# Forming the product of the two routing matrices of layer 1 once on the chip, with both instruction lists newly ordered

**Profiler page.** One profiled execution on the slowest core, in us unless ns is written; L12 is line 12 of the kernel. 1 busy time (PEld: TensorE's weight loads), 2 busy tenths in 40 slices (PEclk: granted clock), 3 DMA queues, 4 the chain that ended last, 5 costly groups with the idle time before them and its releaser, 6 DMA issues.

```text
span 814.9 us, 12433 instructions
## 1 busy us (share of the span) xinstructions
PE 656.1 (81%) x3772; PEld 437.7 (54%) x3772; DVE 574.0 (70%) x1805; ACT 292.6 (36%) x673; POOL 216.2 (27%) x224
## 2 busy tenths in 40 slices
PE   4799979899978999867599565899898985499991
PEld 2455545464343443335499333666775552499991
DVE  2928696968799687896455579379878686377773
ACT  3241313135415466532276343224241341144330
POOL 4112010123031050023245610112212337134441
PEclk9899989999989999988599656899999985599996
DMA  9999999000000000000111200000005001111216
GB/s 264 291 202 181 199 212 132 0 1 1 1 1 0 27 15 0 1 1 17 50 53 58 69 0 0 1 1 2 1 1 216 27 18 46 44 52 52 58 55 167
DMA packets 68152, 51.24 MB, mean 63 GB/s; under 512 B 4992, under 2 KB 65468, under 8 KB 67849
## 3 DMA queue, kind: packets, MB, share of 16 engines
q1 hardware_dynamic: 61002, 41.78, 24.8%
q0 software_dynamic: 3520, 7.27, 2.7%
q10 hardware_dynamic: 3583, 1.62, 0.8%
HBM read 21.05 MB, written 29.61 MB: 62 GB/s over the span
## 4 chain that ended last, share of the span: by engine, by line
PE 46%; DVE 33%; issue 6%; POOL 4%; DMA 4%; ACT 3%; DVEq 2%; SPq 1%; ACTq 1%; POOLq 0%
PE pa L1981 6%; PE pa L1059 6%; PE pa L536 5%; PE pa L519 4%; DVE x L704 4%; PE py L551 4%; DVE shifted L744 3%; DVE g L742 3%; PE td L494 3%; PE py L1994 3%; POOL rows L918 3%; PE td L586 3%; DVE bn_st L640 2%; PE py L1070 2%; DVE K L1684 2%
## 5 line engine op out<-in xcount | busy, mean ns | idle before, releaser
L903 POOL TENSOR_TENSOR rstd_x<-var,mhalf 128x4 f32<-128x4 f32 x32 | 33.1, 1035 | 289.3 <-DVE var L647 289.2
L1817 POOL DMA_INDIRECT outputs<-qT,dest x62 | 62.8, 1013 | 98.0 <-DVE dest L1907 83.7
L1981 PE MATMUL pa<-xnT,shifted 128*128 128x128 f32 x652 | 84.7, 286 | 1.5 <-ACT xnT L1941 1.5
L1981 PEld LDWEIGHTS pa<-xnT,shifted 128*128 128x128 f32 x652 | 80.9, 202 | 2.3 <-DVE shifted L1862 2.3
L1059 PE MATMUL pa<-qT,K 128*128 128x512 f32 (+1 forms) x160 | 73.9, 601 | 3.9 <-ACT prob L1196 2.6
L860 ACT ACTIVATE xn_rows<-x,shift_x,rstd_x 128x128 f32<-128x128 f32 x128 | 52.6, 484 | 56.9 <-POOL shift_x L905 56.9
L1196 ACT ACTIVATE prob<-pa,nmax 128x512 f32<-128x512 f32 (+1 forms) x80 | 54.2, 684 | 40.1 <-DVE nmax L1416 39.5
L877 ACT ACTIVATE prob<-pa 128x512 f32<-128x512 f32 (+1 forms) x96 | 50.2, 600 | 50.3 <-PE pa L536 50.3
L742 DVE TENSOR_REDUCE g<-pa 128x8 f32<-128x616 f32 x64 | 50.9, 795 | 16.5 <-PE pa L519 15.7
L1416 DVE TENSOR_REDUCE nmax<-pa 128x1 f32<-128x512 f32 (+1 forms) x80 | 52.3, 686 | 7.0 <-PE pa L1059 6.6
L1994 PE MATMUL py<-shifted,prob 128*128 128x128 f32 x404 | 54.8, 279 | 2.8 <-DVE prob L1896 2.2
(11 more groups left out here) (240 smaller groups left out, 1211.8 us busy)
## 6 DMA issues: line engine op xcount, KB each, us to landing
rows<-no_row SPq DMA_DIRECT2D x2, 10400.0 KB, 95.0
big<-in_big SPq DMA_DIRECT2D x1, 4288.0 KB, 12.9
big<-in_big SPq DMA_DIRECT2D x1, 4112.0 KB, 14.8
qT<-rows SPq DMA_DIRECT2D x60, 65.0 KB, 1.9
prob<-outputs SPq DMA_DIRECT2D x8, 256.0 KB, 3.8
x<-in_x SPq DMA_DIRECT2D x4, 256.0 KB, 8.3
W<-in_W SPq DMA_DIRECT2D x2, 512.0 KB, 3.6
prob<-outputs ACTq DMA_DIRECT2D x4, 256.0 KB, 6.6
```

What stands on the lines that cost most here:

```text
L1817: pool.indirect_dma_start(w.outputs[:, :], bass.IndirectOffsetOnAxis(ap=w.dest[:, place, j:j + 1], axis=0), w.tile_y[:, place, j, :], None ...
L1981: mm = pe.matmul(w.pa[:, bank, i * P:(i + 1) * P], first[:, j, (half * nc + i) * P:(half * nc + i + 1) * P], w.tile_rowsT[:, j * P:(j + 1) ...
```

**Timings so far.**

| | before |
|---|---|
| median of 3 runs | 816.35 us (812.11 to 817.69) |
| profiled execution: time / span | 816.71 / 814.9 us |
| granted TensorE clock, mean | 0.883 |
| TensorE busy | 656.1 us (81%) |
| VectorE busy | 574.0 us (70%) |
| ScalarE busy | 292.6 us (36%) |
| GpSimd busy | 216.2 us (27%) |
| chain that ended last | TensorE 46%, VectorE 33%, issue 6%, GpSimd 4%, DMA 4%, ScalarE 3% |

**Task.**

```python
def _L1_ffn_ref(hidden_states, w_red, wg, w1, b1, w2, b2):
    x = hidden_states.reshape(-1, c)
    red = x @ w_red                       # (2048, 128) @ (128, 16)
    wg_n = wg / jnp.maximum(jnp.linalg.norm(wg, axis=1, keepdims=True), 0.0001)
    logits = red @ wg_n.T                 # (2048, 16) @ (16, 8)
    gates = jax.nn.softmax(logits, axis=1)
    idx = jnp.argmax(gates, axis=1)
    scores = jnp.take_along_axis(gates, idx[:, None], axis=1)
    h = jax.nn.gelu(jnp.einsum('td,edf->etf', x, w1) + b1[:, None, :], approximate=False)
    y = jnp.einsum('etf,efd->etd', h, w2) + b2[:, None, :]
    out = jnp.take_along_axis(y, idx[None, :, None], axis=0)[0]
    out = out * scores
```

**Modification.** The transposed w_red joins that of wg in step I1, and a new piece I3 multiplies the two into w_route (128x8) once. Piece L1 does nothing any more: L2 multiplies the turned rows by w_route. Both lists are new: most words of them have moved by some places, and the dummy products of the C words go from 52 to 95 in ORDER_A and from 25 to 34 in ORDER_C (the sums of n+1 over their C words).

```diff
--- before.py
+++ after.py
@@ -98,22 +98,23 @@
 
 
 ORDER_A = words(
-    "P00 P10 P01 N00 Q00 P11 Q10 P02 S00 P12 S10 N10 Q01 S20 P03 Q11 I00 P13 S30 A00 A10 Q02 A20 I10 S01 I20 A30 S11 "
-    "Q12 C50 J00 J10 S21 Q03 S31 G00 S02 G10 S12 C10 G20 A01 A11 A21 E00 E10 A31 E20 J01 Q13 J11 E30 B00 S22 G01 S32 "
-    "G11 A02 B10 A12 G21 A22 E01 A32 B20 E11 J02 E21 E31 B01 J12 C50 S03 S13 S23 S33 U00 B11 G02 A03 G12 U10 A13 G22 "
-    "A23 A33 U01 V00 U20 V10 E02 C00 C20 J03 B21 V01 X00 U11 X10 E12 J13 X20 X30 X40 X50 E22 Y00 Y10 E32 Y20 G03 B02 "
-    "G13 U21 G23 Z00 E03 U02 Z10 V11 B12 X01 X11 C10 Z20 C80 E13 X21 B22 X31 V02 Z30 U12 E23 X41 L00 X51 L10 E33 L20 "
-    "B03 U22 Y01 B13 L30 V12 B23 C20 X02 U03 X12 U13 V03 R00 U23 V13 Y11 X22 X32 X42 X52 Y02 Y21 X03 Y12 Z01 X13 Y22 "
-    "X23 Z11 X33 X43 X53 Z21 R10 Z02 Y03 Y13 Z12 C80 Z31 Y23 L01 L11 Z22 Z03 Z13 R20 Z32 L02 C40 L12 Z23 L21 K0 L31 "
-    "C20 C20 Z33 L22 L03 K1 L32 L13 K2 R01 R11 L23 R02 L33 R21 R03 K3 ")
+    "P00 P10 P01 Q00 P11 N00 Q10 N10 P02 P12 S00 S10 Q01 P03 S20 Q11 S30 I00 A00 P13 A10 Q02 A20 I10 S01 I20 A30 I30 "
+    "S11 Q12 J00 J10 Q03 S21 S31 C30 G00 S02 G10 S12 G20 A01 A11 A21 E00 E10 A31 Q13 E20 J01 E30 B00 J11 S22 G01 S32 "
+    "G11 A02 G21 A12 B10 A22 E01 A32 B20 E11 J02 E21 E31 B01 C80 J12 S03 S13 G02 S23 C30 S33 B11 A03 U00 G12 U10 A13 "
+    "V00 G22 A23 A33 C10 B21 U01 U20 V10 E02 J03 X00 V01 X10 U11 X20 E12 X30 X40 X50 E22 Y00 J13 Y10 E32 C60 C40 Y20 "
+    "G03 C80 G13 B02 U21 Z00 G23 U02 E03 V11 C70 Z10 X01 X11 B12 B22 X21 Z20 E13 X31 Z30 U12 X41 V02 C30 X51 E23 L00 "
+    "E33 L20 B03 U22 Y01 B13 V12 L30 B23 X02 U03 X12 X22 U13 V03 R00 U23 Y11 X32 X42 V13 X52 Y21 Y02 X03 Y12 Z01 X13 "
+    "Y22 X23 Z11 X33 X43 X53 R10 Y03 Z21 Z02 Y13 Z12 C30 Z31 L01 Y23 C70 Z22 Z03 C30 Z32 Z13 R20 L02 Z23 C70 L21 K0 "
+    "C10 L31 C20 Z33 L22 L03 K1 L32 C40 R01 R11 K2 L23 R02 L33 C10 R03 R21 K3 C60 ")
 ORDER_C = words(
-    "V02 V12 V03 V13 F0 D00 D10 Q00 Q10 D01 D02 D11 H00 D12 Q01 H10 Q02 Q11 M00 D03 H01 M10 Q12 O00 H02 H11 O10 H12 "
-    "F1 G0 C00 M01 E00 C80 D13 M02 E10 E20 E30 M11 B00 M12 B10 O01 O02 W0 O11 S00 G1 S10 E01 C20 O12 E11 G2 S20 Q03 "
-    "Q13 E21 S30 H03 E31 A00 H13 A10 B01 A20 B11 M03 E02 E12 A30 W1 S01 E22 J00 S11 J10 M13 S21 L00 O03 S31 E32 O13 "
-    "A01 G3 B02 E03 L10 E13 A11 A21 A31 E23 T0 B12 W2 J01 S02 E33 B03 B13 S12 S22 W3 S32 S03 S13 S23 R0 J11 A02 A12 "
-    "A22 S33 A32 L01 A03 L11 A13 J02 A23 T1 J12 R1 A33 L02 L12 J03 T2 C30 C10 J13 R2 L03 L13 C50 T3 R3 ")
-
-FILLS_A = {"P0": 1, "P1": 1, "Q0": 1, "Q1": 1, "I1": 1, "I2": 1, "G0": 1, "B0": 1, "U0": 1, "V0": 1, "V1": 1, "Y0": 1, "Z0": 1, "L0": 1, "L1": 1,
+    "V02 V03 V12 V13 F0 D00 D10 D01 D02 Q00 Q10 D03 D11 H00 D12 Q01 H10 Q02 Q11 M00 H01 M10 Q12 O00 H02 H11 O10 F1 "
+    "H12 G0 M01 E00 C00 C20 C10 C30 M02 E10 E20 E30 M11 B00 D13 M12 B10 O01 O02 W0 O11 S00 O12 G1 S10 E01 G2 Q03 E11 "
+    "S20 Q13 E21 S30 H03 E31 H13 A00 B01 A10 A20 C10 B11 M03 E02 E12 A30 W1 E22 S01 J00 S11 C40 M13 J10 S21 O03 L00 "
+    "S31 E32 O13 G3 E03 E13 A01 L10 B02 A11 A21 A31 E23 T0 B12 W2 J01 S02 E33 B03 B13 S12 C20 S22 W3 S32 C10 S03 S13 "
+    "S23 R0 A02 A12 J11 A22 S33 L01 A32 L11 A03 A13 J02 T1 A23 R1 J12 A33 L02 L12 J03 C20 C20 T2 J13 R2 L03 L13 C40 "
+    "T3 C00 R3 ")
+
+FILLS_A = {"P0": 1, "P1": 1, "Q0": 1, "Q1": 1, "I1": 1, "I2": 1, "G0": 1, "B0": 1, "U0": 1, "V0": 1, "V1": 1, "Y0": 1, "Z0": 1, "L0": 1,
            "R1": 1, "K": 1}
 FILLS_C = {"V0": 1, "Q0": 1, "Q1": 1, "H0": 1, "M0": 1, "M1": 1, "G": 1, "W": 1, "L0": 1}
 
@@ -216,6 +217,7 @@
     w.w_red = sb("w_red", [P, 16])
     w.wg = sb("wg", [NE, 16])
     w.wgT = sb("wgT", [16, NE])
+    w.w_route = sb("w_route", [P, NE])
     w.wg_norm = sb("wg_norm", [NE, 18])
     w.sigs = sb("sigs", [32, NE])
     w.gate2 = sb("gate2", [P, NT, NE])
@@ -312,6 +314,7 @@
     w.tile_rows = w.qT[:, 0:2].rearrange("p k n -> p (k n)")[:, 0:UNROLL * RW].rearrange("p (t d) -> p t d", d=RW)
     w.last_y = [w.py[:, 0, 0:P], w.py[:, 1, 0:P], w.td[:, 0:P]]
     w.tile_y, w.tile_rowsT = w.qT[:, 2:4].rearrange("p k (t d) -> p k t d", t=UNROLL), w.xnT[:, 0]
+    w.w_redT = w.V1[0:16, 1].rearrange("r g i d -> r (g i d)")[:, 0:P]
     idle = w.K1[:, :, :, :, :, :].rearrange("p k g c h j -> p (k g c h j)")
     n = NB * NT * S
 
@@ -965,6 +968,10 @@
             pe.wait_ge(w.signed, 1)
             q.open_td()
             q.to_td(w.peT, w.sigs[:, :])
+        elif piece == 3:
+
+            q.open_td()
+            pe.matmul(w.td[:, 0:NE], w.w_redT, w.wgT[:, :], start=True, stop=True).then_inc(s.td_full, 1)
         elif piece == 2:
 
             q.open_ta()
@@ -980,7 +987,8 @@
             mm.then_inc(s.ta_full, 1)
             pe.wait_ge(w.wg_step, 3)
             q.open_td()
-            pe.transpose(w.td[0:16, 0:NE], w.wg[:, :], w.ident[0:NE, 0:NE]).then_inc(s.td_full, 1)
+            pe.transpose(w.td[0:16, 0:NE], w.wg[:, :], w.ident[0:NE, 0:NE])
+            pe.transpose(w.td[0:16, P:2 * P], w.w_red[:, :], w.ident[:, :]).then_inc(s.td_full, 1)
 
     def scores0(k, t):
         if t == 0:
@@ -1100,12 +1108,10 @@
     def logits1(k, piece):
         if piece == 0:
             q.turn_xn(s.xn3_ready, k)
-        elif piece == 1:
-            q.rows_by(w.w_red[:, :], k)
         elif piece == 2:
             q.open_td()
-            pe.wait_ge(s.ta_out, filled(ORDER_A, FILLS_A, "L1", k))
-            q.to_td(w.qT[0:16, k], w.wgT[:, :])
+            pe.wait_ge(s.ta_out, filled(ORDER_A, FILLS_A, "L0", k))
+            q.to_td(w.xnT[:, k], w.w_route[:, :])
 
     def rows1(k, piece):
         if piece == 0:
@@ -1165,7 +1171,7 @@
             act.activation(w.sigs[:, :], w.sigs[:, :], ACT.Sign).then_inc(w.signed, 1)
         elif piece == 1:
             a.empty_ta(w.gate2T[0:NE, :], rows=NE)
-        else:
+        elif piece == 2:
             a.empty_ta(w.gate2T[:, :])
 
     def gates0(k, piece):
@@ -1199,8 +1205,6 @@
     def logits1(k, piece):
         if piece == 0:
             a.empty_ta(w.xnT[:, k])
-        elif piece == 1:
-            a.empty_ta(w.qT[0:16, k], rows=16)
         elif piece == 3:
             a.exp8(k, 6, s.route_shifted, s.route_exped)
 
@@ -1345,9 +1349,14 @@
     def later(k, piece):
         if piece == 2:
             return
+        if piece == 3:
+            d.take_td()
+            d.td_done(dve.tensor_copy(w.w_route[:, :], w.td[:, 0:NE]))
+            return
         if piece:
             d.take_td()
-            d.td_done(dve.tensor_copy(w.wgT[:, :], w.td[0:16, 0:NE]))
+            c.mark(dve.tensor_copy(w.wgT[:, :], w.td[0:16, 0:NE]))
+            d.td_done(dve.tensor_copy(w.w_redT, w.td[0:16, P:2 * P]))
             return
         dve.wait_ge(w.loaded, 16 * N_REST)
         c.link(dve.tensor_tensor(w.wg_norm[:, 0:16], w.wg[:, :], w.wg[:, :], ALU.mult))
```

**Predicted.** Stage A was taken as bounded by TensorE and VectorE in turn, its last stretch by GpSimd's scatters. 816.4 - 3 (product) + 5 (dummy products) - 8 (clock and order) = 810 us, range 799 to 820.

**After the run.** The edit saved 1.4% of the run time.

The changed kernel takes 803.05 us (median of 4 runs, 800.65 to 805.12) against 814.23 us for the kernel before beside it (4 runs, 812.01 to 817.69). The ratio is 0.986, with a 95% interval of 0.983 to 0.989: 11 us or 1.4% faster.

A forecast was written before the change was run, and what follows sets the result against it.

The forecast's parts named there:

- The product taken away saves about 3 us: End of stage A: product and copy off the chain, about 2 us; earlier ranks, 1 to 2; forming w_route costs under 1.
- The second term: Routing in stage A: ranks of batch 1, which start the scatters, come one key step sooner, 1 to 2 us.
- The gain lies in the tail of stage A: End of stage A, at the routing: last batches about 2 us sooner, ranks of batch 1 another 1 to 2 us.
- In the tail the dummy products fall into idle time, elsewhere they cost 5 us, and clock and order return 8: 52 added dummy products, 20 us of TensorE: idle time hides the tail's; others cost 5 us, clock and order return 8.
- The slower rival: TensorE's queue: 12 of 20 us dummy products on chain, clock returns 2, giving 823 us; chance over 1% slower 0.12.

**Why the prediction was right, and where it was wrong.**

**The main cause.** The kernel became faster, 803.05 us against 814.23, chiefly because of the order of some twenty steps in the first 55 us, far from the routing. With that early part of the list alone in the new order the kernel took 808.57 us, ratio 0.992 (0.989 to 0.996): 6.2 us of the 11. In the profile of the kernel before, TensorE issued a small product into the PSUM bank td there, and its next product into the same bank had to wait 3.34 us, until VectorE, with other work ahead in its list, had emptied the first; the granted clock of the window from 28 to 56 us was 0.82. With the new early order that wait was gone, the clock of the window was 1.00, and TensorE turned the gates of layer 2 at 49.0 us instead of 55.4. Moving one step, the fourth tile of scores of batch 0, ahead of that small product gave a ratio of 0.9955 (0.993 to 0.998). That the wait and the clock behind it are the way in which the order acts is therefore likely, but not shown to the end: moving only VectorE's set-up also removed this wait in the profile and raised the clock of the window to 0.94, and the time did not fall (1.002, 0.999 to 1.006).

The granted clock here is a mean of two levels, 1.2 and 2.4 GHz, and the prices stand in the trace: a product of scores takes 1.23 us at the lower and 0.68 us at the upper level. The Trainium skill, "TensorE: Matmul & The Clock Gate", Part 1, says that the throttled clock is the default and that activity releases it; the trace agrees, with products of 0.68 us ahead of the wait of 3.34 us, of 1.23 us behind it and of 0.68 us again at 56.2 us, when TensorE had been working.

**"The product taken away saves about 3 us": wrong.** It was reckoned at 2 us on the chain of the last batches and 1 to 2 us from ranks that start sooner, less than 1 us for forming the product. With the product alone, in the old lists, the kernel took 813.67 us, ratio 0.9991 (0.996 to 1.002). In its profile the product was off the chain, but the tail of stage A (from the last turn of the attention's output to the last ranks) lasted 45.0 us against 40.7 before, as its granted clock was 0.62 instead of 0.83; the loop over the experts of layer 1 began only 0.8 us sooner. The mean clock of the timed runs was lower too, in the median 0.8805 against 0.887. ScalarE's busy time fell by 2.8 us in the changed kernel, but ScalarE had only 3% of the chain that ended last. The step that failed is taking work off the chain at its own length, as if the clock of what stays on it didn't move. The second term, ranks of batch 1 that start the row of scatters sooner, needs the new list and so isn't tested by that run, but the profiles have it at nothing: the row begins 33.9 us after the attention's last turn before the change and 33.8 us after it.

**"The gain lies in the tail of stage A": wrong.** The prediction looked for the effect of the new order mostly where the product acts, from 340 us on. The tail took 40.7 us before and 41.1 us after; the lead at its beginning was already 8.3 us. The low clock of the first slices stood on the page before (digits 9899), and of the first 60 us the prediction priced only the forming of the product.

**"In the tail the dummy products fall into idle time, elsewhere they cost 5 us, and clock and order return 8": the net had the right sign, the terms were misplaced.** A dummy product is one whose result nobody reads. Windows with 10 and 14 idle us of 30 do not say that the idle time stands where a dummy product is queued. In the tail the dummy products on the chain that ended last went from 3.53 to 6.74 us, and over the whole chain from 10.9 to 14.4 us, so 3.5 us more; the tail, which was given no cost, has 3.2 us of that. Put into the old order, the tail's 43 dummy products in place of 20 gave 0.9995 (0.997 to 1.002), with a median clock of 0.897 instead of 0.887: the time stayed while the clock rose. Taken out of the changed kernel, the same 43 took about half the gain with them: 810.39 us, ratio 0.993 (0.990 to 0.996) where the whole change has 0.986 and, in a second measurement, 0.988. In the profiles the tail then lasts 43.9 us at a clock of 0.56 instead of 41.1 us at 0.77, with VectorE's work unchanged at 33.56 us. So in this order the clock that they held was worth more than their own time on the chain. The slower rival, 12 us of the added dummy products on the chain and 2 back from the clock, 823 us, had the right mechanism and the wrong sizes: 3.5 us more of them lay on the chain.

**Why the time was nevertheless in the range.** 810 us was predicted with a range of 799 to 820, and 803 was measured; the gain was 11 us instead of 6. That is luck more than insight: the main cause was not among the steps of the sum, and errors in both directions cancelled in part within a range 21 us wide. The order alone was given too little (8 us less 5 for the dummy products, against 6.2 us for its first part alone and, by the difference of the ratios, 3 to 5 us for the rest with the dummy products), and the product too much (3 us against 0.7 by its ratio, which is not distinguishable from 0).

**What stays open.** The whole change has 0.986 to 0.988, its early part 0.992; the remaining 3 to 5 us have no single cause. The new list of stage C alone gave 1.0008 (0.998 to 1.004); the early order with the tail's dummy products gave 0.9922 (0.989 to 0.995). In the profiles the rest lies in two stretches. From the first experts to the attention of layer 1 it is 93.8 us in all three profiles with the new list of stage A, 97.8 or 94.4 to 94.5 with the old one; but the attention behind it is 1.3 to 2.3 us longer with the new list, and VectorE's busy time in the stretch is 73.5 us instead of 76.6, so part of this is work moved across the mark. The first part of stage C (from the load of layer 1's outputs to that of layer 3's weights) takes about 159 or 162.5 us, and both are seen with one and the same list of stage C. With the old list of stage A, the profiles that won the first of these lost 4.3 us in the tail (45 instead of 41 us); the new list with its dummy products keeps both. Which of the moves in its middle does that was not tried, and whether the dummy products of stage A have a hand in stage C is not shown.

**What to carry to other kernels.**

Ahead of a change of many steps, cut the trace at marks and look at every stretch where the granted clock is below full or one engine waits for over 2 us, not only where the named computation sits: here a new order of some twenty steps around a wait of 3.3 us near the start was worth 6.2 us, and four products and four copies off ScalarE nothing that could be measured. When a small product needs a shared bank again soon, put TensorE work that doesn't depend on the bank between the two uses. Look on the chain, and not only at the idle share of a window, for what a dummy product displaces. And test parts of such a change together too: dummy products that gave nothing in the old order were worth about half the gain in the new one.

**What the runs showed of the hardware.**

The same instructions in the same order can meet another clock in another execution. Two profiles of the changed kernel had a clock of 0.94 and 0.98 from 28 to 56 us and turned the gates of layer 2 at 49.9 and 48.2 us. With an unaltered list of stage C, in two kernels that differ only ahead of it, the 10 us behind the experts of layer 2 had a clock of 0.68 in one profile and 1.00 in the other, and the first part of stage C took 162.5 or 159.0 us; the kernel before was timed between 808.2 and 819.3 us in 31 runs. The Trainium skill, "TensorE: Matmul & The Clock Gate", Part 1, says that the number of products run at the lower clock varies from run to run of the same kernel; the profiles agree that the clock of a stretch varies, and show that the difference can be 3.5 us. So one profile's difference of 3 to 4 us was here no evidence for the list it was seen in: only the timed runs could tell.

The waits of TensorE for VectorE from 17 to 50 us summed to 4.9 us before (3.3 + 1.6) and to 5.0 us with the fourth tile of scores moved ahead (2.4 + 1.5 + 1.1), yet the gates of layer 2 were turned 3.3 us sooner, at a clock of 0.94 instead of 0.82 from 28 to 56 us, and the time fell by 0.45%. So here the sum of the waits did not tell the time lost. Nor did the clock of that one window: with only the set-up moved the waits summed to 4.1 us (2.3 + 1.1 + 0.7), the clock was 0.94 as well, and the timed runs showed no gain (1.002, 0.999 to 1.006).

More dummy products raise the clock and lengthen the chain at once. Sixteen more of them within the tail of the kernel with the old order took its clock there from 0.83 to 0.90 in the profile, and the tail from 40.7 to 42.1 us; over twelve timed runs the mean clock was 0.897 in the median instead of 0.887, at a ratio of 0.9995 (0.997 to 1.002).
